# Rows of 704 bytes in place of 672 in a graph kernel's message store, with shared scratch and a larger area for transfers' lists

## The diff under test

`ROW` goes from 168 to 176 values, which are 672 and 704 bytes. `slots`, the zero source, `pay` and `msgs` all have that row. The scratch of the norm (`upd`, `lin`, `sq`, `centred`) becomes views of the spill path's buffers, the attributes' input buffers become views of `picks`, and the first fill of `picks` goes. The area for the lists of GpSimd's transfers is given as 32768 bytes where it was left at its default.

```diff
-ROW = 168
+ROW = 176
...
-        so.attr = [sb(f"attr_n{b}", [P, 4, P * 4], F32, early) for b in range(2)]
+
+        so.attr = [picks[:, 4 * P * 4 * b:4 * P * 4 * (b + 1)].rearrange("p (g e) -> p g e", g=4) for b in range(2)]
...
-        upd = sb("upd", [P, D])
-        lin = sb("lin", [P, D])
+        upd = spill_tab[:, D:2 * D]
+        lin = spill_rows
         h = sb("h", [P, D])
         stats = sb("stats", [P, 8])
-        sq = sb("sq", [P, D])
-        centred = sb("centred", [P, D])
+        sq = spill_msg
+        centred = spill_tab[:, 0:D]
...
             for q in range(4):
                 ve.memset(pay[q][:, :, :], 0.0)
-                ve.memset(pick_b[q][:, :], 0.0)
...
-    nc = bacc.Bacc("TRN2", target_bir_lowering=False, num_devices=1)
+    nc = bacc.Bacc("TRN2", target_bir_lowering=False, num_devices=1, dynamic_dma_scratch_size=32768)
```

## What the kernel has to compute

```python
# one layer; edge_index = stack([src, dst]): row = src, col = dst
xj = node_features[col]                        # gather, 200000 x 160
m0 = s @ Wm_ss * dist + (v . r_vec) @ Wm_vv + s @ Lm_s
m1 = (s @ Wm_sv) x r_vec + (v @ Wm_vs) * dist + v @ Lm_v
msg = concat([m0, m1])                         # 200000 x 160
agg = segment_sum(msg, row, num_segments=n)    # 12500 x 160, row is random
u0 = einsum('nu,nv,uvw->nw', xs, a0, Wu_ss) + einsum('nui,nvi,uvw->nw', xv, a1, Wu_vv) + xs @ Lu_s
u1 = einsum('nu,nvi,uvw->nwi', xs, a1, Wu_sv) + einsum('nui,nv,uvw->nwi', xv, a0, Wu_vs) + xv @ Lu_v
x = layernorm(x + (node_features + concat([u0, u1])))
```

## The kernel as it stood

| | |
|---|---|
| time, median of 3 | 9092.53 us (9084.56 to 9094.6) |
| profiled execution, its own time | 9089.67 us |
| its span | 9088.1 us |
| mean granted TensorE clock | 0.837 |
| PE / PEld / DVE / ACT / POOL busy | 67% / 49% / 66% / 42% / 62% |
| moved | 1372.60 MB, mean 151 GB/s |
| HBM read / written | 587.20 MB / 784.08 MB |

### One profiled run, no edit

How to read it: one execution, slowest core, us unless ns; L and a number is a source line. 1 busy time by engine, 2 the same in 40 slices (tenths; PEclk the granted TensorE clock), 3 DMA queues, 4 the chain that set the end, 5 groups by cost and what they waited for, 6 DMA issues and landing times.

```text
span 9088.1 us, 133249 instructions
## 1 busy us (share of the span) xinstructions
PE 6124.9 (67%) x33695; PEld 4457.1 (49%) x33695; DVE 5972.8 (66%) x7512; ACT 3778.6 (42%) x11870; POOL 5611.1 (62%) x3978
## 2 busy tenths in 40 slices
PE   3555555555554777777777777777775777777777
PEld 2444444444443555555555555555553555555554
DVE  4555555555555766666666666566663888888888
ACT  1222222222222444444444444444442666666665
POOL 1555555555556255555555555555555999999999
PEclk6677777777776888888888888888887999999999
DMA  6666666666564355555555555555553222222221
GB/s 179 189 190 187 192 191 187 189 191 190 187 192 137 110 172 170 171 167 170 169 167 171 168 173 167 168 172 166 171 164 107 81 80 82 83 83 83 83 83 62
DMA packets 692540, 1372.60 MB, mean 151 GB/s; under 512 B 106047, under 2 KB 500077, under 8 KB 666863
## 3 DMA queue, kind: packets, MB, share of 16 engines
q10 hardware_dynamic: 84636, 590.82, 20.8%
q1 hardware_dynamic: 455091, 499.42, 18.1%
q0 software_dynamic: 152736, 281.45, 9.3%
HBM read 587.20 MB, written 784.08 MB: 151 GB/s over the span
## 4 chain that ended last, share of the span: by engine, by line
PE 33%; another core or an unknown queue 22%; issue 15%; DVE 11%; ACT 8%; POOL 7%; ACTq 2%; SPq 1%; DMA 1%; DVEq 0%; POOLq 0%
PE turn_ps L1200 7%; PE node_ps L1211 6%; PE prods_ps L1177 5%; POOL work L667 4%; DVE upd L983 3%; DVE work L954 3%; DVE upd L960 3%; POOL picks_sb L667 2%; PE m_ps L1110 2%; PE node_ps L1224 2%; PE node_ps L1110 2%; PE s_ps L1092 2%; ACT onehot L1581 2%; ACT pay L1467 1%
## 5 line engine op out<-in xcount | busy, mean ns | idle before, releaser
L591 POOL DMA_INDIRECT slots<-pay,slot x3136 | 3092.9, 986 | 2144.3 <-issue 1511.0
L954 DVE TENSOR_TENSOR work<-prods_ps,xt 125x1024 f32<-125x1024 f32 x800 | 958.7, 1219 | 1298.1 <-remote 806.1
L647 POOL TENSOR_TENSOR q<-xt,yv 125x3072 f32<-125x3072 f32 x200 | 1094.2, 5471 | 1155.2 <-PE turn_ps L1200 1120.5
L1178 PE MATMUL prods_ps<-w_bil,ys_t 64*125 64x512 f32 x2400 | 1416.7, 687 | 0.0
L1211 PEld LDWEIGHTS node_ps<-msgs,onehot 128*125 128x125 f32 x6800 | 952.4, 192 | 294.5 <-issue 270.3
L983 DVE TENSOR_REDUCE upd<-work 125x48 f32<-125x3072 f32 x300 | 1005.9, 3353 | 126.9 <-POOL work L667 120.2
L1211 PE MATMUL node_ps<-msgs,onehot 128*125 128x160 f32 x6800 | 998.6, 306 | 129.8 <-ACT onehot L1581 126.6
L1575 ACT ACTIVATE onehot<-node_iota,msgs 128x125 f32<-128x125 f32 x3400 | 1028.7, 393 | 110.6 <-POOLq L635 80.2
L1177 PE MATMUL prods_ps<-w_bil,a_t 64*125 64x512 f32 x1600 | 864.1, 642 | 248.0 <-DVE work L954 158.8
L1177 PE MATMUL prods_ps<-w_bil,ys_t 64*125 64x512 f32 x800 | 550.8, 774 | 631.2 <-DVE work L954 498.9
L960 DVE TENSOR_REDUCE upd<-work 125x16 f32<-125x1024 f32 x800 | 950.0, 1208 | 0.0
(11 more groups left out here) (231 smaller groups left out, 11268.7 us busy)
## 6 DMA issues: line engine op xcount, KB each, us to landing
msgs<-slots ACTq DMA_DIRECT2D x200, 1428.0 KB, 6.1
slots<-zero ACTq DMA_DIRECT2D x183, 1386.0 KB
win<-table SPq DMA_DIRECT2D x784, 160.0 KB
picks<-picks_sb SPq DMA_DIRECT2D x196, 512.0 KB
picks_sb<-picks SPq DMA_DIRECT2D x196, 512.0 KB
table<-tab SPq DMA_DIRECT2D x200, 350.0 KB
slots<-pay,slot POOLq DMA_INDIRECT x3136
spill_in<-spill_sums SPq DMA_DIRECT2D x200, 80.0 KB, 2.0
```

What stands on the lines that cost most here:

```text
L591: g.indirect_dma_start(out=slots[layer][:, :], out_offset=bass.IndirectOffsetOnAxis(ap=slot[q][:, j:j + 1], axis=0), in_=pay[q][:, j, :], ...
L647: g.tensor_tensor(q3[0:HM, :].rearrange("p (i u v) -> p i u v", i=3, u=V), xt[nb][0:HM, S:D].rearrange("p (u i) -> p i u", i=3).unsqueeze( ...
L954: ve.tensor_tensor(third(r), prods_ps[r % 2][0:HM, :].rearrange("p (w u) -> p w u", u=S), X[:, 0:S].unsqueeze(1).broadcast_to([HM, ROUND / ...
L1178: te.matmul(prods_ps[r % 2][0:HM, 512:1024], ys_t[S:P, :], w.bil[S:P, 512 * r:512 * r + 512], start=True, stop=True).then_inc(s["prods"], 1)
```

## Timing with the edit

Change in run time: +0.47%.

The changed kernel takes 9137.69 us (median of 10, 9111.2 to 9148.83) beside 9093.44 us for the kernel before (median of 10, 9072.75 to 9120.49). The ratio is 1.0047, with a 95% interval of 1.0034 to 1.0060. Measured once more beside other runs of the kernel before it was 1.0026 (1.0014 to 1.0038). Both say slower. It is the same program both times, and the two intervals overlap only between 1.0034 and 1.0038, 31 to 35 us; so a ratio can move from one series to the next by more than its interval suggests.

What follows compares the result with a forecast made beforehand. Engines wait for transfers in the first stage; TensorE is at 75% in the second, VectorE and GpSimd near 90% in the third. 9092 + 40 - 15 - 35 gives about 9083 us, between 8930 and 9180.

Steps and rivals of the forecast that it cites:

- the bytes: First two stages: rows 4.8% longer; 30 us lost in the first, a third of the strict 90 us, and 10 us in the second.
- Alignment: Both transfer-fed stages: 704-byte rows always start at multiples of 64 bytes, so scatters may land sooner; some 35 us gained.
- List area: GpSimd's scatter calls: twice the area halves the long calls, some 65 us of its time, at most 10 us seen.
- Dropped fill: The first fill of picks goes, which saves a few us.

## Looking back

### Why the prediction was wrong

**The outcome and its main cause.** The kernel became slower, by 0.47% in the first series and by 0.26% in a second one. The main cause is the longer row, as far as the runs show one: with the list area at its default, going from 672 to 704 bytes moved the ratio from 1.0003 to 1.0017, and with the larger area from 1.0009 to 1.0026. The mean of the two steps is 0.16%, with 0.13% of uncertainty either way, about 14 us. The shared scratch alone measured 1.0003 (0.9992 to 1.0014), nothing. The larger list area cost 0.06 and 0.09% in the same four kernels, not clear of noise. But the first measurement of the whole change (1.0047), and a kernel with its larger area and row pitch whose scatters wrote only 672 bytes (1.0038), both lie above all kernels with the default area (1.0017 at 704 and 1.0019 at 736 bytes), so the area may cost more beside longer rows. The 0.2% between the two measurements of the whole stays unexplained.

What it is about the longer row that costs is open too. The bytes are the obvious reading, but rows of 736 bytes, with 9.5% more bytes in place of 4.8%, took 1.0019 beside 1.0017, and taking the added bytes out of the scatters alone gave nothing back. A rival that no run separates: the length of a row also moves other buffers in SBUF. A store that the change does not touch took 7.5 us to land in all three kernels with 672-byte rows and 8.7 us in all five with longer ones, 736 bytes no worse than 704. That costs 2.3 us before the first scatter; whether other transfers suffer in the same way later was not tested. The durations of packets cannot show it: in this store they took 27.0 and 27.7 ns, 3% more where the landing came 15% later.

**The step that failed: the gains set against the bytes.** The forecast was 9083 us, with faster the likeliest side. It added 40 us for the bytes and then took off 15 us for the list area and the dropped fill, and 35 us for the alignment of rows at 64 bytes. Its range held the time; its direction was wrong. None of the deductions showed as a gain:

- *Alignment, minus 35 us.* No row priced it, and it was entered as a gain all the same. With 672 bytes scattered to starts at multiples of 64 the two packets of 8 rows took 252.4 ns, and at multiples of 32, 248.6 ns, and that kernel was slower than the one before (1.0038). Rows of 736 bytes, aligned no better than 672, took 1.0019 beside 1.0017 for 704. The Trainium skill, "DMA: Bandwidth & Descriptors", section "How a descriptor splits into AXI transactions", says that a read that does not start at a multiple of 256 bytes also pays for the bytes ahead of its start. Put to the starts of these writes, that rule would give 672 bytes at random multiples of 32 an estimated 24.5 beats of 32 bytes and 704 at multiples of 64 an estimated 25, 2% more, and 672 at multiples of 64 an estimated 24, 2% less. The traces show 5.2% more and 1.5% more, so these writes do not follow the rule for reads.
- *List area, minus 10 us.* It took every eighth scatter call to be a long one, as the list area wraps, from a short stretch of the trace. The whole trace before has 138 calls over 1.1 us among 3136, all 138 in the first stage. In 1000 to 1400 us they are numbers 2, 5, 19, 30, 39, 54, 70, 83 and so on of 230, at no fixed distance; in 5000 to 5400 us none of 160 is long. With the larger area 157 are long, so it took none away. The mean call is 986 ns before and 989 ns after. In the first stage before, a scatter lands 1.9 to about 7 us after its call (1st and 99th percentile), and at most 5 earlier calls are in flight when one starts. After the change it is again at most 5, so the added room was not used.
- *Dropped fill, a few us.* VectorE did finish its first fills 3.9 us earlier (its last constant is made at 13.93 us, where it was 17.87 us), but then it waits for the attributes' transfer. The rows (start, length, operation, idle time and what ended it), before and after:

```profile
17.87 0.20 DVE L719 TENSOR_SCALAR rank_bound<-rank_bound 128x98 f32<-128x98 f32 x1
27.98 0.43 DVE L735 CAST src_f<-src_i 128x512 f32<-128x512 int32 x1 [9.91 <-DMA attr_n<-edge_attr]
...
55.20 0.43 DVE L735 CAST src_f<-src_i 128x512 f32<-128x512 int32 x1 [9.20 <-DMA attr_n<-edge_attr]
```

```profile
13.93 0.21 DVE L719 TENSOR_SCALAR rank_bound<-rank_bound 128x98 f32<-128x98 f32 x1
27.74 0.43 DVE L735 CAST src_f<-src_i 128x512 f32<-128x512 int32 x1 [13.61 <-DMA picks_sb<-edge_attr]
...
60.05 0.43 DVE L735 CAST src_f<-src_i 128x512 f32<-128x512 int32 x1 [14.12 <-DMA picks_sb<-edge_attr]
```

The saved 3.9 us became 3.7 us more of idle time at once. The second piece of attributes then came 4.85 us later. Over all kernels it was used at 53.7 to 55.2 us with 672-byte rows and at 56.3 to 60.1 us with longer ones. It shares the engines with the first zero fills, which had grown by 4.8%; that this is the reason was not isolated.

**The step that held in direction: the bytes.** The forecast allowed 30 us in the first stage and 10 in the second for longer rows. The 30 was a third of what the added bytes would take if the stage followed them strictly, and no row gave that third. The two comparisons with the area held give 13 to 15 us in all (2 to 26 us with their uncertainty). That 9092 and 40 lie close to the 9138 us of the first series is therefore luck, since the rows alone explain only part of that loss. Some 5 us lie before the first scatter, which had no term: about 3 us by the later attributes and 2.3 us by two slower stores. The rest is in the first stage as far as single traces tell (2761 to 2795 us with 672-byte rows, 2787 to 2822 us with 704, 2778 us with 736). The second stage was 2 us longer with 704 bytes on average, less than its scatter from trace to trace.

**Why 130 us more of transfer work cost so little.** The first stage is not held by its transfers all the time. Its transfers from 1500 to 1563 us, a little over two chunks, before (busy tenths in 40 slices of 1.6 us, then GB/s):

```profile
DMA  1571059999975456331049678199996544813300
GB/s 55 162 210 56 0 137 393 343 286 305 311 239 197 153 177 224 101 115 55 0 129 262 179 209 329 57 310 277 333 290 199 168 144 146 285 70 107 105 4 0
```

The same 63 us after the change, at another point of a chunk (busy tenths):

```profile
DMA  1112957711999966487311073945999636989762
```

In each chunk before, the engines are near full for some five slices, when the fill, the picks and the windows of a chunk are all issued. Then they fall to half and to nothing, while GpSimd gives out scatters one by one at 1.27 us each (0.96 us and 0.30 us between calls). My reading is that a longer row lengthens the full part and the empty part takes most of it up; that was argued from this view and not isolated. Rows of 736 bytes added another 130 us of transfer work on each engine and moved the ratio by 0.02% only, which fits; a further loss of the size that 704 bytes brought is within its uncertainty. Which wait passes the rest of the first stage's loss on was not isolated.

### What to carry to other kernels

A behaviour that no row prices should widen the range and not move the forecast: here two such credits, 45 us together, turned a small loss into a forecast gain. Before a larger area for lists is worth anything, count the calls in flight: with at most 5, and no more of them with the larger area, more room changed nothing here. Read a period off a few hundred calls, not off a few, and do not count extra transfer time in full where the engines have idle slices: here about a ninth of it showed (13 to 15 us of 130, uncertain by nearly as much). For effects of 0.1 to 0.2%, give the interval of a difference and not only of each ratio; the same program measured twice differed by 0.2%.

### What the runs showed of the hardware

- A scatter of 128 rows is not cut into even packets. With 672-byte rows each engine's 8 rows went as 7 and 1 (4704 and 672 bytes), with 704 as 6 and 2 (4224 and 1408), with 736 as 6 and 2 again. The total grew nearly with the bytes: 248.6, 261.6 and 269.4 ns for 5376, 5632 and 5888 bytes.
- A store that the change does not touch became slower with the longer rows. The records' store (count, size, median us to landing) before, with 704-byte rows, and with 736-byte rows:

```profile
edge_recs<-edge_out SPq DMA_DIRECT2D x3, 2048.0 KB, 7.5
```

```profile
edge_recs<-edge_out SPq DMA_DIRECT2D x3, 2048.0 KB, 8.7
```

```profile
edge_recs<-edge_out SPq DMA_DIRECT2D x3, 2048.0 KB, 8.7
```

  With 672-byte rows and the shared scratch it was 7.5 us again. Three of these lie one after another before the first scatter. The first did not change (12.72 us before, 12.68 us after); the second and third went from 7.53 to 8.67 us each, which is 2.3 of the 5 us lost there. The source buffer can lie at another place in SBUF when the rows change, and that may be why; it was not tested.
- SyncE's own register instructions were slower while GpSimd gave out scatters. In the first stage before, its fused register operations took 0.245 us on average during and right after a scatter call and 0.092 us elsewhere, with 31% of them over 0.3 us beside 5%. After the change it was 0.250 and 0.080 us, so this is a trait of the stage and not of the change.
